# Inverse roots on GpSimd tile by tile, shorter pipeline lags, and two gate products amid the routing

### Which function is being tuned?

```python
def _layernorm(x, axis=-1, eps=1e-05):
    m = jnp.mean(x, axis=axis, keepdims=True)
    v = jnp.var(x, axis=axis, keepdims=True)
    return (x - m) / jnp.sqrt(v + eps)

# first attention, its end
out = jnp.einsum('bhij,bhjd->bhid', jax.nn.softmax(scores, axis=-1), v)
out = out.transpose(0, 2, 1, 3).reshape(Bx, Sx, EMB) @ Wo + bo

# first mixture
scores = jax.nn.sigmoid(x2 @ gate_weight.T)
s = scores + gate_bias
group_scores = top2_of_each_group(s).sum(-1)      # 4 groups of 2 experts
gmask = the_two_best_groups(group_scores)
idx = top2_of(jnp.where(gmask, s, -inf))
w = scores_at(idx) / (scores_at(idx).sum(-1) + 1e-06)
h = silu(x2 @ w1[e].T) * (x2 @ w3[e].T)           # for each of the 8 experts
y = sum over e of (h @ w2[e].T) * w[e]
z = silu(x2 @ sw1.T) * (x2 @ sw3.T) @ sw2.T       # the shared expert
```

### Which lines change?

In the first attention the inverse root of the variance is computed by GpSimd for each tile, as (variance + eps) to the power -0.5, in place of a square root on ScalarE and a reciprocal on VectorE for four tiles at once. The lag of the normalisation falls from 11 to 7 steps, of the turn and its copy from 12 to 8, and of the gate product and its copy from 13 to 9. In the first mixture the gate products of the first two dense experts of the first block stand inside the routing chain, ahead of and behind the ranks of the eight experts; before, both stood behind the whole chain.

```diff
@@ -181,6 +181,7 @@
         pkbd = sb("pkbd", [EH, 2, HG, REL])
         pqbd = sb("pqbd", [EH, 2, HG, REL])
         eps = sb("eps", [P, 1])
+        neg_half = sb("neg_half", [P, 1])
         rounding = sb("rounding", [P, 2])
         moments = sb("moments", [P, 2, 6])
         meanvar = sb("meanvar", [P, 2, 2])
@@ -373,6 +374,7 @@
 
             @block.gpsimd
             def _(pool):
+                nc.gpsimd.memset(neg_half[:, :], -0.5)
                 nc.gpsimd.memset(eps[:, :], EPS).then_inc(cleared, 1)
                 nc.gpsimd.memset(ones16[:, :], 1.0).then_inc(cleared, 1)
                 nc.gpsimd.memset(rounding[:, 0:1], ROUND).then_inc(cleared, 1)
@@ -654,6 +656,12 @@
                 pool.wait_ge(d_ps, PAIRS)
                 for slot in range(2, RING):
                     nc.gpsimd.memset(v_slots[slot], 0.0).then_inc(v_clean, 1)
+                for t in range(NT):
+                    pool.wait_ge(ln2, 2 * t + 2)
+                    nc.gpsimd.tensor_scalar(sdevs[:, 0, t:t + 1], meanvars[:, t, 1:2], EPS, None, ALU.add).then_inc(sdev2, 1)
+                    pool.wait_ge(sdev2, t + 1)
+                    nc.gpsimd.tensor_tensor(sdevs[:, 1, t:t + 1], sdevs[:, 0, t:t + 1], neg_half[:, 0:1], ALU.pow)\
+                        .then_inc(inv2, 1)
 
             @block.tensor
             def _(pe):
@@ -738,7 +746,7 @@
                                               start=(c == 0), stop=(c == 1))
                     mm.then_inc(g_ps, 1)
 
-                unrolled(NT, [(gate, 13), (turn_x, 12), (project, 6), (turn_o, 5), (attend, 4), (turn_p, 2)])
+                unrolled(NT, [(gate, 9), (turn_x, 8), (project, 6), (turn_o, 5), (attend, 4), (turn_p, 2)])
 
             @block.scalar
             def _(act):
@@ -775,20 +783,12 @@
                     nc.scalar.activation(ot[:, t % 2, :, :].rearrange("p g t -> p (g t)"), bank[4][0:EH, 0:2 * P],
                                          ACT.Copy).then_inc(ot_kept, 1)
 
-                def deviation(t):
-                    if t % GROUP != GROUP - 1:
-                        return
-                    act.wait_ge(ln2, 2 * t + 2)
-                    tiles = slice(t + 1 - GROUP, t + 1)
-                    nc.scalar.activation(sdevs[:, 0, tiles], meanvars[:, tiles, 1], ACT.Sqrt, bias=eps[:, 0:1])\
-                        .then_inc(sdev2, 1)
-
                 def copy_x(t):
                     act.wait_ge(x_turned, t + 1)
                     nc.scalar.activation(xnT_p[:, :, t * P:(t + 1) * P],
                                          bank[6][:, 0:2 * P].rearrange("p (c t) -> p c t", c=2), ACT.Copy).then_inc(x_kept, 1)
 
-                unrolled(NT, [(exponent, 1), (copy_x, 12), (deviation, 7), (keep_ot, 5), (keep_p, 3), (keep_o, 4)])
+                unrolled(NT, [(exponent, 1), (copy_x, 8), (keep_ot, 5), (keep_p, 3), (keep_o, 4)])
 
             @block.vector
             def _(dve):
@@ -836,10 +836,7 @@
                     nc.vector.bn_aggr(meanvars[:, t, :], moments[:, t % 2, :]).then_inc(ln2, 1)
 
                 def norm(t):
-                    if t % GROUP == 0:
-                        dve.wait_ge(sdev2, t // GROUP + 1)
-                        nc.vector.reciprocal(sdevs[:, 1, t:t + GROUP], sdevs[:, 0, t:t + GROUP]).then_inc(inv2, 1)
-                        dve.wait_ge(inv2, t // GROUP + 1)
+                    dve.wait_ge(inv2, t + 1)
                     wait(dve, x_turned, t - 1)
                     nc.vector.tensor_scalar(xn[:, t % 2, :], h[:, t, :], meanvars[:, t, 0:1], sdevs[:, 1, t:t + 1],
                                             ALU.subtract, ALU.mult).then_inc(xn2, 1)
@@ -848,7 +845,7 @@
                     dve.wait_ge(g_ps, t + 1)
                     nc.vector.tensor_copy(logits[:, t, :], bank[7][:, 0:NE0]).then_inc(g_kept, 1)
 
-                unrolled(NT, [(keep_gate, 13), (share, 2), (norm, 11), (residual, 6), (shift, 0)])
+                unrolled(NT, [(keep_gate, 9), (share, 2), (norm, 7), (residual, 6), (shift, 0)])
 
 
         r0, sig_done, routed = sem("r0"), sem("sig_done"), sem("routed")
@@ -987,6 +984,13 @@
                     ins.then_inc(r0, 1)
                     dve.wait_ge(r0, count[0])
 
+                def gate(blk, e):
+                    n = blk * EXP + e
+                    dve.wait_ge(silu_done, n + 1)
+                    wait(dve, y_ps, 4 * n - 8)
+                    nc.vector.tensor_tensor(hidden0[:, e % 3, :], silu0[:, e % 3, :], bank[2 * (e % 3) + 1][:, :],
+                                            ALU.mult).then_inc(hid_done, 1)
+
                 s, chosen, rank = rt
                 shape8 = [P, NT, NE0]
                 dve.wait_ge(sig_done, 1)
@@ -1000,7 +1004,9 @@
                 link(nc.vector.tensor_scalar(grank, grank, 2.0, None, ALU.is_lt))
                 link(nc.vector.tensor_copy(chosen[:, :, :].rearrange("p t (g k) -> p t g k", k=2),
                                            grank.unsqueeze(3).broadcast_to([P, NT, GROUPS, 2])))
+                gate(0, 0)
                 ranks(link, s[:, :, :], NE0, lower8[:, :], rank[:, :, :], chosen[:, :, :])
+                gate(0, 1)
                 link(nc.vector.scalar_tensor_tensor(s[:, :, :], rank[:, :, :], 2.0, chosen[:, :, :],
                                                     ALU.is_lt, ALU.mult))
                 link(nc.vector.tensor_tensor(s[:, :, :], s[:, :, :], logits[:, :, :], ALU.mult))
@@ -1010,13 +1016,6 @@
                 link(nc.vector.tensor_tensor(comb[:, :, 0:NE0], s[:, :, :],
                                              small[:, :, 1:2].broadcast_to(shape8), ALU.mult))
                 nc.vector.tensor_copy(small[:, 0, 0:1], small[:, 0, 0:1]).then_inc(routed, 1)
-
-                def gate(blk, e):
-                    n = blk * EXP + e
-                    dve.wait_ge(silu_done, n + 1)
-                    wait(dve, y_ps, 4 * n - 8)
-                    nc.vector.tensor_tensor(hidden0[:, e % 3, :], silu0[:, e % 3, :], bank[2 * (e % 3) + 1][:, :],
-                                            ALU.mult).then_inc(hid_done, 1)
 
                 def add(blk, e):
                     n = blk * EXP + e
@@ -1059,10 +1058,11 @@
                     nc.vector.tensor_scalar(wproj16, wproj32, ROUND, QMAX, ALU.subtract, ALU.min).then_inc(scw, 1)
 
                 nc.vector.memset(peak[:, :], 0.0).then_inc(amw, 1)
-                gate(0, 0)
                 for blk in range(NB):
                     for e in range(EXP):
-                        if e + 1 < EXP:
+                        if blk == 0 and e == 0:
+                            pass
+                        elif e + 1 < EXP:
                             gate(blk, e + 1)
                         elif blk + 1 < NB:
                             gate(blk + 1, 0)
```

### Where does the old version spend its time?

One profiled execution on the slowest core, in us unless ns is written; L12 is line 12 of the kernel. 1 busy time (PEld: TensorE's weight loads), 2 busy tenths in 40 slices (PEclk: granted clock), 3 DMA queues, 4 the chain that ended last, 5 costly groups with the idle time before them and its releaser, 6 DMA issues. The chain is left out here.

```text
span 772.9 us, 14518 instructions
## 1 busy us (share of the span) xinstructions
PE 643.9 (83%) x4576; PEld 466.0 (60%) x4576; DVE 420.0 (54%) x1102; ACT 268.5 (35%) x653; POOL 177.7 (23%) x190
## 2 busy tenths in 40 slices
PE   6699998949988999999928524587599999999991
PEld 6689997937854555555513213474267777777771
DVE  0156664158737566565666899687643444444440
ACT  0123333315731111111128794552033434444440
POOL 3021211040003000000034252000325444554432
PEclk9799998558968999999965555555899999999997
DMA  9733221255002000000000053888122233322323
GB/s 291 144 95 102 78 80 28 61 113 64 2 1 32 1 1 0 1 0 1 0 1 1 7 50 28 198 247 293 38 39 43 45 49 50 48 43 48 50 22 97
DMA packets 93958, 48.12 MB, mean 62 GB/s; under 512 B 68037, under 2 KB 86630, under 8 KB 93862
## 3 DMA queue, kind: packets, MB, share of 16 engines
q1 hardware_dynamic: 80498, 33.52, 18.5%
q0 software_dynamic: 10048, 11.51, 8.6%
q10 hardware_dynamic: 3348, 2.28, 1.2%
HBM read 35.52 MB, written 13.31 MB: 63 GB/s over the span
## 5 line engine op out<-in xcount | busy, mean ns | idle before, releaser
L1866 POOL DMA_INDIRECT sums_of<-xn,token_i x39 | 61.8, 1584 | 100.1 <-ACT xn L1844 94.7
L1775 PE MATMUL bank<-weights,big 128*128 x468 | 82.7, 327 | 1.4 <-ACT big L1835 1.4
L1027 DVE SCALAR_TENSOR_TENSOR h<-bank,comb,h 128x192 f32<-128x192 f32 x144 | 50.3, 411 | 59.0 <-PE bank L943 58.9
L1775 PEld LDWEIGHTS bank<-weights,big 128*128 128x128 f32 x468 | 75.1, 190 | 2.2 <-issue 2.2
L930 PE MATMUL bank<-xnT,weights 128*128 128x512 f32 x144 | 70.3, 612 | 0.5 <-PEq L488 0.5
L971 ACT ACTIVATE qks<-bank 128x512 f32<-128x512 f32 x36 | 21.5, 598 | 133.9 <-PE bank L934 130.2
L943 PEld LDWEIGHTS bank<-weights,qks 128*128 128x128 f32 x288 | 46.8, 193 | 30.6 <-issue 16.3
L943 PE MATMUL bank<-weights,qks 128*128 128x192 f32 x288 | 57.6, 344 | 4.2 <-DVE qks L1018 3.6
L1750 PE MATMUL bank<-qks,big 128*128 x156 | 57.0, 488 | 0.8 <-ACT big L1821 0.7
L1859 POOL DMA_INDIRECT xnT<-x_rows,token_i x39 | 38.2, 980 | 74.4 <-DVE token_i L1625 62.8
L1835 ACT ACTIVATE big<-bank,b1c 128x128 f32<-128x128 f32 x117 | 34.5, 365 | 46.7 <-PE bank L1764 46.7
(11 more groups left out here) (292 smaller groups left out, 1194.9 us busy)
## 6 DMA issues: line engine op xcount, KB each, us to landing
xload<-in_x SPq DMA_DIRECT2D x16, 384.0 KB, 3.2
weights<-in_L_ffn_W SPq DMA_DIRECT2D x8, 576.0 KB, 7.4
big<-in_L_tok_proj_weight SPq DMA_DIRECT2D x4, 576.0 KB, 8.0
qks<-in_L_ffn_W SPq DMA_DIRECT2D x4, 576.0 KB, 5.3
qks<-in_L_ffn_W SPq DMA_DIRECT2D x12, 192.0 KB, 5.8
v_scratch<-vt POOLq DMA_DIRECT2D x32, 48.0 KB, 2.1
pos_scratch<-big SPq DMA_DIRECT2D x8, 192.0 KB, 1.9
xload<-pos_scratch SPq DMA_DIRECT2D x8, 192.0 KB, 2.7
```

What stands on the lines that cost most here:

```text
L1027: nc.vector.scalar_tensor_tensor(tile, bank[6 + k // 2][:, (k % 2) * E:(k % 2 + 1) * E], comb[:, ds(blk * TPB + k, 1), e:e + 1].rearrange( ...
L1775: mm = nc.tensor.matmul(bank[6 + u][:, 0:E], hiddenT[:, u, c * P:(c + 1) * P], w2_all[:, ds(expert, 1), c, :].rearrange("p a n -> p (a n)" ...
L1866: pool.indirect_dma_start(out=sums_of, out_offset=bass.IndirectOffsetOnAxis(ap=token_i[:, t:t + 1], axis=0), in_=xn[:, t % 2, :], in_offse ...
```

### How fast was the old version?

| | |
|---|---|
| time before, median of 3 runs | 775.66 us (774.94 to 776.75) |
| the profiled execution's own time | 775.14 us |
| its span in the profile | 772.9 us |
| TensorE matmul busy | 643.9 us (83%) |
| VectorE busy | 420.0 us (54%) |
| ScalarE busy | 268.5 us (35%) |
| GpSimd busy | 177.7 us (23%) |

### Did it help?

The edit saved 1.2% of the run time.

| | before | changed |
|---|---|---|
| median | 776.20 us (774.94 to 776.82, 4 runs) | 766.38 us (765.90 to 767.22, 4 runs) |
| ratio | | 0.9881, 95% interval 0.9863 to 0.9900 |
| span of the profiled execution | 772.9 us | 765.6 us |
| ScalarE busy | 268.5 us | 261.1 us |
| GpSimd busy | 177.7 us | 191.5 us |

The account below looks back on a forecast made before the run. TensorE, which runs the dense stage without a pause, was taken to start late in two stretches, the end of first attention and the routing. 5 + 2 = 7 us of 775.66 gave 768.7 us, range 765 to 772.5.

Parts of the forecast that it names:

- The tail: End of first attention, last variance to last gate logits: three of seven steps stay, about four sevenths of 11.42 us go, 6.5 us.
- The work given back in earlier steps: First attention's tile pipeline: turns, gates and copies fall into four earlier, fuller steps, costing 1.5 us, leaving net 5 us.
- GpSimd's root off the path: First attention: GpSimd's two small operations a tile have most of a 2.5 to 3 us step and should stay off the path.
- The feared case: First attention: GpSimd's power over 3 us a tile, VectorE's norm waiting at all 16, 13 us lost, near 782 us; slower 0.04.
- Nothing from ScalarE's relief: First attention: roots leaving ScalarE alone give nothing, within 1 us; the rival said shorter pipeline steps, 3 to 5 us faster.
- The first gate product: Routing, before the dense stage: TensorE's 3.56 us wait shrinks as the product comes amid the routing chain; 2 us kept.

### Why was the prediction right, and where its terms were off?

**The main cause.** TensorE runs the dense stage almost without a pause once it has begun, so the kernel is faster by what it begins earlier. The changed kernel's third expert's down product starts 7.4 us earlier than before, and from there to the end the two traces are equal within 0.1 us. Some 4.9 us of it lie ahead of the dense stage: its first product starts at 223.59 us instead of 228.45. That is the shorter lags' work. The other 2.5 us lie at the start of the dense stage, where the first gate product no longer stands behind the routing chain. The runs bear the split out: with the roots and the lags, but without the moved gate products, the kernel was 4.9 us faster than before (770.01 against 775.48, ratio 0.9937), with the gate products alone 3.3 us (771.83, ratio 0.9958), with both 9.2 us, and 8.8 us when it was run again. How much of the 4.9 is the roots' own is open (see ScalarE's relief below).

**The tail (6.5 us were said to go; 7.5 did).** The prediction took four sevenths of 11.42 us, as if all steps cost the same. They do not: the last four took the longest. Two of the last copies of logits in the kernel before, and two windows of it (busy time of TensorE's matmuls, its weight loads, VectorE, ScalarE and GpSimd, granted clock, DMA share, GB/s):

```profile
223.53 0.17 DVE L849 COPY logits<-bank 128x8 f32<-128x8 f32 x1 [1.76 <-PE bank L737]
...
225.75 0.17 DVE L849 COPY logits<-bank 128x8 f32<-128x8 f32 x1 [1.76 <-PE bank L737]
```

```profile
215.00:220.00 5.00, 3.74 (x23) 2.78 (x21) 2.69 (x13) 1.61 (x5) 0.00 (x0) 0.96 0.00 0
220.00:225.00 5.00, 3.89 (x14) 3.00 (x14) 0.91 (x4) 0.88 (x3) 0.00 (x0) 0.50 0.00 0
```

The late steps are 2.2 us apart at a granted clock of 0.50, that is 1.2 GHz; two of the first tail steps (copies of logits at 216.62, 217.81 and 219.36 us) took 1.19 and 1.55 us at 0.96, near 2.4 GHz. TensorE, with a turn and a small gate product per step and a wait for the copy between them, was busy 3.89 us of 5 there. From the last aggregate to the last copy the change leaves 3.92 of 11.42 us. With lags halfway between, five steps behind the last aggregate, it was 7.56 us, and the kernel 2.2 us slower by the ratios than the changed one (0.9915 against 0.9887), 1.3 by the medians.

**The work given back in earlier steps (1.5 us were said; 2.4 it was, and 0.2 came ahead of it).** From the aggregate of tile 1 to that of tile 15 the kernel took 36.60 us before and 39.00 after. The four steps from tile 3 to tile 7 account for 1.3 us, the two before them for 0.65: nearly all of them had no turns and gates before, and now have them beside the softmax. The steps from tile 11 to tile 15 account for 0.58, which is the wait named next. The two errors, 1.0 us too little off the tail and 0.9 us too little given back, nearly cancelled, which was luck: 5.0 us net were forecast, 4.9 is what the start of the dense stage shows.

**GpSimd's root off the path (mostly right).** The addition took 0.22 us and the power 0.57, and about 1.0 us passed from the end of an aggregate to the start of the normalisation that could wait for it (219.34 to 220.34). In full steps VectorE has the softmax to do meanwhile. It waited only 3 times in 16 tiles, 2.4 us in all, two of the three for the last two tiles. So the root did not stay wholly off the path: 0.94 us of the 3.92 us tail are such a wait. The feared case, a power of over 3 us that holds up every tile, did not come.

**Nothing from ScalarE's relief (held, as far as can be seen).** With the roots on GpSimd, but the old lags and gate products, the pipeline took 36.30 us instead of 36.60 from tile 1 to tile 15, and the tail the same 11.42 us. The kernel's time was 1.8 us lower (0.4 to 3.2). These 1.8 us cannot be divided surely: of the trace's lead of 1.5 us at the last logits 1.2 is there at tile 1 already, ahead of which the full clock came at about 174.1 us instead of 178.7, and 0.5 us of the times lie outside the span. That GpSimd does the root matters in another way: it is what lets the short lags be. With each tile's root on ScalarE at the same lags the kernel took 780.76 to 790.63 us, by the ratios about 18 more than the changed one (1.0111 against 0.9881). Exp and Sqrt then took turns with a table load of 1.28 us each, in a ring with VectorE in which two steps lasted 8.08 instead of 5.97 us. TensorE stood still 11.7 us in all, in 8 waits, until ScalarE's copies were there, and was granted a clock of 0.74 over 21 us, where the changed kernel had 1.00, and 0.50 over the 30 us behind them. The Trainium skill, page "ScalarE: Activation LUTs", section "What ACT_TABLE_LOAD costs", gives about 1283 ns for the load itself, which agrees with 1.28 us, and about 1380 ns for a drain with it. No such drain shows here: in that kernel ScalarE's copy ended at 201.64 us and the load began at 201.66, and behind the next load (204.36 to 205.64) the square root began at 205.66.

**The first gate product (2 of 3.56 us were said to stay won; 2.54 did).** The reason given for not getting all 3.56 us was right: the wait comes back as 1.92 us, at the second expert's down product, for the weighted adds behind the routing chain. That is 1.64 us. The term left out is the clock. With the shorter tail TensorE entered the dense stage 4.9 us sooner, and its first two groups of up matmuls took 4.43 us (223.59 to 228.02) instead of 5.30 (228.45 to 233.75). The granted clock reached its full level about 3.0 us behind the first dense product in the three traces with the short lags (the changed kernel twice, and the one without the moved gate products), and 4.8 to 5.3 us behind it in the three with the old lags. Why it comes sooner is not shown. The SiLU of the first expert came sooner with them, so that VectorE's gate product, now amid the routing, waited 0.45 us for it, not 1.29 us as with the old lags. The two parts help each other here. From the first up to the third down product the trace shows 25.11 us before, 25.98 with the lags alone, 23.42 with the gate products alone and 22.57 with both: moving the gate products is worth 1.7 us at the old lags and 3.4 us at the new.

**The sum.** Forecast 7 us, 768.7 us; measured 766.38 us, 9.2 us less by the ratio. The traces hold 7.3 us. Of the rest 0.5 us lies outside the span, 2.21 us before and 1.67 after. The remaining 1.4 us are put down to which executions were profiled and to the clock that they drew: the changed kernel's was the slowest of its four (767.22 us), that of the kernel before, 775.14 us, lay below its median, and the spans of the kernel before went from 770.2 us at a mean clock of 0.849 to 775.3 at 0.844. Whether the change makes the low draws rarer, or they only fell so in these runs, is not settled. That nothing else hides is argued from the two traces, not shown.

### What carries over to other kernels?

In a software pipeline the lag of its last stages is paid in full behind the last tile; count the steps that stand behind the last item, and price each with the clock of that stretch, not with a mean, and take off what the earlier steps get to do instead (here 2.4 of 7.5 us). A small operation that forces a group (here a square root whose table load was shared by four tiles) can be what sets the lag: ask which engine could do it one tile at a time, and price the ring that it closes with the engines that wait for it. When a wait's releaser is an operation in the middle of a chain, cutting the chain open there gives at most the way to the next thing behind the same chain, here 1.64 of 3.56 us.

### What did the runs show of the hardware?

- GpSimd's float power of a 128x1 column took 0.57 us (0.567 to 0.599 over 16 tiles of the changed kernel), the addition before it 0.22 us, 0.44 at the most.
- TensorE at half clock stayed there though hardly a gap shows (the ends of its matmuls are modelled): with each tile's root on ScalarE it was busy 28.99 of 30 us, in small transposes and products, at a granted clock of 0.50, with 4.8 us for a step that takes 2.67 us at full clock.
- The moment at which the full clock comes differs between executions of the same instructions. It came at about 178.8 us in the changed kernel, 179.1 when it was run again and 174.1 in the kernel with roots and lags alone, whose program is the same up to there. Tiles 0 and 1 were aggregated 3.78, 3.82 and 2.78 us apart; behind that point the steps were alike. The Trainium skill, page "TensorE: Matmul & The Clock Gate", section "Part 1: The HAM clock gate", says of one kernel in different runs that its number of matmuls at half clock, ahead of the first rise, varies; these traces agree, with about 4.7 us between two of the rises.
- The time outside the profiled span (device time less span) was 1.62 to 1.71 us in every run of the kernels with roots on GpSimd and 1.84 to 2.48 us in every run of those with roots on ScalarE. No run tells why.
